# The experts' up projection as one fp32 multiplication instead of three passes over split operands

## The chip, the cores and the metric

The kernel runs on one core of one Trainium2 chip. The metric is the device time of one execution in microseconds (us), the median over several runs.

## The reference

The input `x` has 8 sequences of 256 tokens, 128 wide; a context of 64 tokens goes with each sequence. The layer is a first cross attention (16 heads of 64), then a block of causal self attention (16 heads of 8), cross attention and a mixture of experts, each with a residual and a layer norm. The change touches the mixture of experts alone, in which all eight experts are computed for all tokens:

```python
def _moe(x, rw, rb, w1, b1, w2, b2):            # E = 8, D = 128, FF = 512, K = 2
    router_weights = softmax(xf @ rw + rb)
    topw, topi = top_k(router_weights, K); topw = softmax(topw)
    combine = zeros((T, E)).at[arange(T)[:, None], topi].add(topw)
    h = gelu(einsum('td,edf->etf', xf, w1) + b1[:, None, :])      # the up projection
    eo = einsum('etf,efd->etd', h, w2) + b2[:, None, :]           # the down projection
    return einsum('etd,te->td', eo, combine)
```

## The kernel before

The work is cut into eight groups `g`, one sequence each. A group passes through four parts: L (the first cross attention), S (self attention), C (cross attention) and M (router and experts). Each part is a list of small steps with two-letter names. The table `TIMES` gives each step an offset within its part and `START` gives each part of each group a start; `pipeline()` sorts all steps by the sum into one list, `ORDER`. Every engine and the DMA queue of SyncE (SP) walk through that same list and run their share of each step, so the order on each engine is fixed, and semaphores alone set the times. Groups overlap: while group g is in M, later groups are in C, S and L. At the start only L and S steps are there to run, at the end only M steps.

Steps that matter here:

- FW (`fold`, L817): weights are folded into each other. KK and KV (L836, L843): keys and values of the first attention. LX transposes the normalised tokens, LS (L859) makes scores, and VectorE takes their maxima and shifts them (L553, L554); LP sums (L560) and GpSimd multiplies (L406); LT transposes, LV (L880) multiplies by the values; L566 adds the residual; SP transposes the tokens for S.
- SE, SV (L941, L954): self-attention scores and values. ScalarE takes the exponential (L463), GpSimd masks it (L400), TensorE multiplies, VectorE copies the result out (L531).
- WS.0 to WS.7: VectorE splits the up weights of one expert into a high and a low part, `w1_high` and `w1_low` (`split_high_low`, L719, three instructions for each 256 columns, so six for an expert: L724 masks the low bits off, L726 casts to f32r, L727 subtracts). They stand at offsets 0, 10, 20, 12074, 17816, 28929, 31439 and 42463 of their own part W. The raw weights come in two DMAs of four experts each (L287, L336) into `w1_in`, which is the memory of `hid`; the second waits until four experts are split.
- RX transposes the tokens of a group for the experts into PSUM; ScalarE copies them to `x3T` (L477); VectorE splits `x3T` into `x_high` and `x_low` (L743). RL multiplies `x3T` by the router weights; RE, RT, RG, RD on VectorE and ScalarE turn logits into the weights `comb` (L674 to L698); RC (L1098) transposes `comb` on TensorE and waits for it.
- MU.e (`up`, L1001): the up projection of expert e: four chunks of 128 hidden units, each of three matmuls of 256 tokens (high by high, high by low, low by high) added up in PSUM. Twelve TensorE instructions. ScalarE applies the GELU (L487) into `hid`.
- MD.e (`down`, L1017): the down projection, eight fp32 matmuls of 128 columns; each stands in the trace as two instructions, so sixteen. VectorE adds the result, weighted by `comb`, to the tokens (L712).

All matmuls go through one helper, so L806 is the line of nearly all of them in the profile and tile names tell them apart. An fp32 matmul appears there as two weight loads and two matmul instructions, a matmul on f32r operands as one of each.

Of the kernel before, what the change touches and what calls it, by code (L numbers as in the profile page):

```python
# [8 lines left out]
F32R = mybir.dt.float32r  # L33
U32 = mybir.dt.uint32
ALU = mybir.AluOpType
# [3 lines left out]
P = 128  # L39
# [13 lines left out]
NEG = -1.0e30  # L53
HIGH_BITS = 0xFFFFF000
RMS_EPS, LN_EPS = 1e-6, 1e-5
# [23 lines left out]
MD.7@10288 MN@12016 MO@14641  # L79
WS.0@0 WS.1@10 WS.2@20 WS.3@12074 WS.4@17816 WS.5@28929 WS.6@31439 WS.7@42463  # L80
"""
# [6 lines left out]
PART = {"K": "L", "L": "L", "S": "S", "C": "C", "R": "M", "M": "M", "W": "W"}  # L88

# [28 lines left out]
def xattn_layer_kernel(nc, x, ctx_t, wq_t, wk_t, wv_t, wo, norm_w, sa_w, ca_w, bqk, rows, router_w,  # L118
                       w1, b1, w2, b2, out):
    with ExitStack() as stack:  # L120
        def sb(name, shape, dt=F32):
            return stack.enter_context(nc.sbuf_tensor(name, shape, dt))

        def sem(name):
            return stack.enter_context(nc.semaphore(name))
# [11 lines left out]
        w2_sb = fold_w[:, :, :, :].rearrange("p a j n -> p (a j n)").rearrange("p (e c n) -> p e c n", e=E, c=FC)  # L137
        w1_high = sb("w1_high", [P, E, FF], F32R)
        w1_low = sb("w1_low", [P, E, FF], F32R)
        mF = sb("mF", [P, 2, NP, P])  # L140
# [10 lines left out]
        hid = sb("hid", [P, 2, FC, S])  # L151
        w1_in = hid[:, :, :, :].rearrange("p a c n -> p (a c n)").rearrange("p (e f) -> p e f", e=E // 2)
        xT = both(lambda a: sb("xT_" + a, [P, S]))
# [13 lines left out]
        ptc = sb("ptc", [P, 2, 4, S])  # L167
        high_bits = sb("high_bits", [P, S])
        oT = {"S": sb("oT_s", [P, 4, S]), "C": sb("oT_c", [P, 2, S])}
# [12 lines left out]
        b2_sb = sb("b2_sb", [E, D])  # L182
        x3T = sb("x3T", [P, S])
        x_high = sb("x_high", [P, 2, S], F32R)
        x_low = sb("x_low", [P, 2, S], F32R)
        comb = sb("comb", [P, G * GT, E])
# [33 lines left out]
        pads_ready = sem("pads_ready")  # L220
        w1_split = sem("w1_split")
        x_split = sem("x_split")
        consts_ready = sem("consts_ready")
# [50 lines left out]
        def _(sp):  # L274
# [11 lines left out]
            sp.dma_start(b2_sb[:, :], b2).then_inc(ld_layer, 16)  # L286
            sp.dma_start(w1_in, w1[0:E // 2].rearrange("e d f -> d e f")).then_inc(ld_w1, 16)  # L287

# [38 lines left out]
            for kind, g, i in ORDER:  # L327
                if kind == "FW":

                    wait_small_full(sp, SMALL0["FW", 0, 0] + 7)  # L330
                    wait_small_full(sp, SMALL0["FW", 0, 0] + 6)
                    sp.dma_start(w2_sb, w2.rearrange("e (c p) n -> p e c n", p=P)).then_inc(ld_w2, 16)
                if (kind, i) == ("WS", E // 2 - 1):

                    sp.wait_ge(w1_split, E // 2)
                    sp.dma_start(w1_in, w1[E // 2:E].rearrange("e d f -> d e f")).then_inc(ld_w1, 16)  # L336
                if kind in ("SF", "CF"):
                    store_parts(kind[0], g)
                if kind in ("SY", "CY"):
                    stack_parts(kind[0], g)  # L340
                if kind in ("SX", "CX"):
                    store_maxima(kind[0], g)
                if kind in ("SZ", "CZ"):
                    maxima_rows(kind[0], g)
                if kind == "MO":
                    sp.wait_ge(res_ready, g + 1)
                    sp.dma_start(out.rearrange("(t p) d -> p t d", p=P)[:, g * GT:(g + 1) * GT],
                                 xs[:, g * GT:(g + 1) * GT, :]).then_inc(out_done, 16)
# [61 lines left out]
        def _(act):  # L410
# [7 lines left out]
            def copy_small(n, dst, width):  # L418
                wait_small_full(act, n)
                nc.scalar.copy(dst, small[n % NS][:, 0:width]).then_inc(small_free[n % NS], 1)  # L420

            for kind, g, i in ORDER:
# [51 lines left out]
                if kind == "RX":  # L474
                    if g > 0:
                        act.wait_ge(x_split, g)
                    copy_small(n, x3T[:, :], S)  # L477
                if kind == "RE":
# [13 lines left out]
        def _(dve):  # L492
            steps = [0]

            def step(ins):

                steps[0] += 1
                ins.then_inc(dve_step, 1)
                dve.wait_ge(dve_step, steps[0])
# [218 lines left out]

            def split_high_low(x, high, low, done):  # L719

                cols = x.shape[1]
                for at in range(0, cols, S):
                    part = slice(at, at + S)
                    step(nc.vector.tensor_scalar(high_bits[:, :].bitcast(U32), x[:, part].bitcast(U32), HIGH_BITS, None,  # L724
                                                 ALU.bitwise_and))
                    step(nc.vector.tensor_copy(high[:, part], high_bits[:, :]))  # L726
                    last = nc.vector.tensor_tensor(low[:, part], x[:, part], high_bits[:, :], ALU.subtract)  # L727
                    if at + S < cols:
                        step(last)
                last.then_inc(done, 1)  # L730
                dve.wait_ge(done, g + 1 if done is x_split else i + 1)

            for kind, g, i in ORDER:
                a = kind[0]
                n, m = SMALL0[kind, g, i], BIG0[kind, g, i]
                if kind == "FW":
                    fold()
                if kind == "WS":
                    dve.wait_ge(ld_w1, 16 * (2 * i // E + 1))
                    split_high_low(w1_in[:, i % (E // 2), :], w1_high[:, i, :], w1_low[:, i, :], w1_split)  # L740
                if kind == "RX":
                    wait_small_free(dve, n)
                    split_high_low(x3T[:, :], x_high[:, g % 2, :], x_low[:, g % 2, :], x_split)  # L743
                if kind == "KV":
# [59 lines left out]
        def _(pe):  # L804
# [196 lines left out]
            def up(g, e, n):  # L1001

                if (g, e) == (0, 0):
                    pe.wait_ge(w1_split, E)
                    pe.wait_ge(ld_w2, 16)
                if e == 0:
                    pe.wait_ge(x_split, g + 1)
                unit = big_job(n)
                for c in range(FC):
                    part = slice(c * P, (c + 1) * P)  # L1010
                    out_ = unit[:, c * S:(c + 1) * S]
                    mm(out_, w1_high[:, e, part], x_high[:, g % 2, :], stop=False)
                    mm(out_, w1_high[:, e, part], x_low[:, g % 2, :], start=False, stop=False)
                    ins = mm(out_, w1_low[:, e, part], x_high[:, g % 2, :], start=False)
                ins.then_inc(big_full[n % NB], 1)
# [10 lines left out]
            for kind, g, i in ORDER:  # L1026
# [67 lines left out]
                if kind == "RL":  # L1094
                    wait_small_free(pe, SMALL0["RX", g, 0])
                    rows_by(n, x3T[:, :], rw_sb[:, :], E)
                if kind == "RC":
# [42 lines left out]
```

## Time and profile before

| | |
|---|---|
| runs | 561.23, 562.1 and 564.28 us, median 562.1 |
| profiled execution | span 563.1 us from first to last instruction; the page has no other time of it |
| mean granted TensorE clock | 0.976 of 2.4 GHz |
| busy share of the span | TensorE 91% (weight loads 76%), VectorE 74%, ScalarE 50%, GpSimd 19% |
| up projection | 3 x 256 matmul instructions, 128x256 each |
| down projection | 1024 matmul instructions, 128x128 each |

Busy shares are averages over stages that have different limits, and the time of a matmul in the profile includes its way through the array, so that neighbours overlap: the pace of a row of matmuls is read from start to start. In the page's chain of waits the work that ended last is followed back from the last instruction; a stretch of it on one engine is time in which that engine alone set the end.

### The profile page before, as it was taken

How to read it: one execution, taken by the hardware profiler on the slowest of the kernel's cores; microseconds unless marked ns; L12 is line 12 of the kernel's file. 1: busy time of each engine (PE TensorE's matmuls, PEld its weight loads, DVE VectorE, ACT ScalarE, POOL GpSimd, SP SyncE). 2: the span in 40 equal slices, each digit the busy share in tenths (PEclk: the TensorE clock that was granted, in tenths of full speed). 3: DMA queues.
4: the chain of work that ended last, by engine and by line, in shares of the span. 5: the costliest groups of instructions: out<-in, count | busy, mean ns of one | idle time of the engine just before them, and what ended most of it. 6: DMA issues, size and time to landing. Idle time of an engine off the chain costs nothing.

```text
span 563.1 us, 11121 instructions
## 1 busy us (share of the span) xinstructions
PE 510.2 (91%) x4336; PEld 425.3 (76%) x4336; DVE 418.7 (74%) x1041; ACT 278.9 (50%) x526; POOL 105.8 (19%) x126
## 2 busy tenths in 40 slices
PE   1988987989897999999998999999999989999895
PEld 1845755557575768997897889789788869989895
DVE  8699989788997878867688687778868676555433
ACT  1324424323551476458538745853873664464542
POOL 5313224220502211113003001300400220000000
PEclk9989999889997999999999999999999999999798
DMA  9930410141141113300430431143042102000000
GB/s 217 283 128 0 99 16 2 30 85 37 37 112 38 39 47 70 72 3 22 104 73 4 101 67 29 33 95 73 4 116 62 21 3 69 15 1 11 1 9 10
DMA packets 65075, 31.55 MB, mean 56 GB/s; under 512 B 15864, under 2 KB 62720, under 8 KB 65024
## 3 DMA queue, kind: packets, MB, share of 16 engines
q1 hardware_dynamic: 60832, 28.75, 21.1%
q10 hardware_dynamic: 4192, 2.10, 1.6%
q8 instruction: 35, 0.57, 0.4%
q14 instruction: 16, 0.13, 0.1%
HBM read 19.30 MB, written 11.53 MB: 55 GB/s over the span
## 4 chain that ended last, share of the span: by engine, by line
PE 59%; DVE 23%; issue 7%; DMA 7%; SPq 3%; ACT 1%; POOL 0%; ACTq 0%; POOLq 0%
PE small L806 31%; PE big L806 23%; PE small L853 3%; DMA ks<-k_d_S 3%; SPq L298 2%; DVE pr L554 2%; DMA pr<-wk_t 2%; DVE l0m L553 2%; DVE w_low L727 1%; PE big L991 1%; DVE l0s L560 1%; DMA k_d_S<-parts_s 1%; PE big L877 1%; DVE w_high L726 1%; DVE oT_s L531 1%
## 5 line engine op out<-in xcount | busy, mean ns | idle before, releaser
L487 ACT ACTIVATE hid<-big,b_sb 128x256 f32<-128x256 f32 x256 | 100.3, 474 | 79.0 <-PE big L806 78.7
L806 PE MATMUL small<-fold_w,hid 128*128 128x128 f32 x1024 | 127.9, 279 | 0.0
L806 PEld LDWEIGHTS small<-fold_w,hid 128*128 128x128 f32 x1024 | 121.0, 194 | 4.1 <-issue 2.4
L712 DVE SCALAR_TENSOR_TENSOR xs<-small,comb,xs 128x128 f32<-128x128 f32 x128 | 39.0, 346 | 56.5 <-PE small L806 56.3
L806 PE MATMUL big<-x_high,w_high 128*128 128x256 f32 x256 | 78.0, 305 | 0.0
L806 PE MATMUL big<-x_high,w_low 128*128 128x256 f32 x256 | 72.2, 282 | 0.0
L806 PE MATMUL big<-x_low,w_high 128*128 128x256 f32 x256 | 72.2, 282 | 0.0
L605 DVE TENSOR_REDUCE negm_s<-big 128x4 f32<-128x1024 f32 (+1 forms) x48 | 56.6, 1217 | 9.8 <-PE big L806 9.5
L463 ACT ACTIVATE pt<-big 128x768 f32<-128x768 f32 x64 | 48.4, 810 | 14.6 <-PE big L806 14.5
L400 POOL TENSOR_SCALAR_AFFINE_SELECT pt<-pt 128x512 f32<-128x512 f32 x64 | 41.3, 648 | 64.7 <-ACT pt L463 62.8
L806 PEld LDWEIGHTS big<-x_high,w_high 128*128 128x128 f32 x256 | 48.7, 190 | 4.1 <-issue 3.3
L806 PEld LDWEIGHTS big<-x_low,w_high 128*128 128x128 f32 x256 | 48.8, 191 | 0.0
L806 PEld LDWEIGHTS big<-x_high,w_low 128*128 128x128 f32 x256 | 48.7, 190 | 0.0
L806 PE MATMUL big<-ks,qs 96*128 96x512 bf16 (+1 forms) x128 | 39.1, 339 | 7.9 <-DMA ks<-k_d_S 6.8
L406 POOL TENSOR_TENSOR pr<-pr,l0s 128x1024 f32<-128x1024 f32 x16 | 30.5, 1913 | 37.6 <-DVE l0s L561 37.6
L806 PE MATMUL big<-mask_q,identb 128*128 128x256 bf16 x128 | 34.6, 286 | 0.0
L806 PE MATMUL small<-pt,vaug 128*32 128x128 f32 (+1 forms) x512 | 27.5, 337 | 5.8 <-POOL pt L400 3.0
L806 PEld LDWEIGHTS small<-vf,prT 128*128 128x128 f32 x256 | 30.0, 192 | 3.3 <-issue 2.9
L441 ACT ACTIVATE pr<-pr 128x1024 f32<-128x1024 f32 x16 | 16.9, 1056 | 30.2 <-DVE pr L554 30.2
L806 PE MATMUL big<-kf,xnT 128*128 128x512 f32 x64 | 31.4, 619 | 0.5 <-ACT xnT L420 0.5
L806 PE MATMUL small<-vf,prT 128*128 128x128 f32 x256 | 30.6, 275 | 0.2 <-DVE xs L566 0.2
L806 PEld LDWEIGHTS small<-pt,vaug 128*32 128x32 f32 x512 | 14.5, 111 | 20.0 <-issue 7.8
(182 smaller groups left out, 878.4 us busy)
## 6 DMA issues: line engine op xcount, KB each, us to landing
qs<-q_d_s SPq DMA_DIRECT2D x8, 384.0 KB, 4.5
ks<-k_d_S SPq DMA_DIRECT2D x16, 192.0 KB, 5.1
qc<-q_d_c SPq DMA_DIRECT2D x8, 384.0 KB, 4.0
hid<-w SPq DMA_DIRECT2D x2, 1024.0 KB, 9.0
q_d_s<-parts_s SPq DMA_DIRECT2D x8, 192.0 KB, 2.1
k_d_S<-parts_s SPq DMA_DIRECT2D x8, 192.0 KB, 2.2
q_d_c<-parts_c SPq DMA_DIRECT2D x8, 192.0 KB, 2.1
q_d_s<-parts_s SPq DMA_DIRECT2D x8, 128.0 KB, 2.1
```

What stands on the lines that cost most here:

```text
L298: sp.dma_start(dram[g, :, at:at + count * times, :], src).then_inc(parts_stored[a], 16)
L400: nc.gpsimd.affine_select(out=blocks, in_=blocks, compare_op=ALU.is_ge, fill=0.0, base=0, pattern=[[0, 2], [0, 2], [1, P]], channel_multip ...
L406: nc.gpsimd.tensor_tensor(pv, pv, l0s[:, i % 2, :].unsqueeze(2).broadcast_to([P, H, SC]), ALU.mult).then_inc(probs_ready, 1)
L441: nc.scalar.activation(pr[:, i % 2, :], pr[:, i % 2, :], ACT.Exp).then_inc(exp_ready, 1)
L463: nc.scalar.activation(pt[:, (2 * i + k) % 4, :, :], big[(m + k) % NB][:, :].rearrange("p (h n) -> p h n", h=2)[:, :, 0:3 * P], ACT.Exp).t ...
L487: ins = nc.scalar.activation(hid[:, i % 2, c, :], big[m % NB][:, c * S:(c + 1) * S], ACT.Gelu, bias=b1_sb[:, i * FC + c:i * FC + c + 1])
L553: step(nc.vector.reduce_max(l0m[:, t % 2, :], s, AX.X, negate=True))
L554: nc.vector.tensor_tensor(pr[:, t % 2, :].rearrange("p (h k) -> p h k", h=H), s, l0m[:, t % 2, :].unsqueeze(2).broadcast_to([P, H, SC]), A ...
L605: nc.vector.reduce_max(dst, big[n % NB][:, :].rearrange("p (h k) -> p h k", k=keys), AX.X, negate=True).then_inc(big_free[n % NB], 1)
L712: ins = nc.vector.scalar_tensor_tensor(xs[:, g * GT + t, :], small[n % NS][:, t * D:(t + 1) * D], comb[:, g * GT + t, e:e + 1], xs[:, g * ...
L806: return nc.tensor.matmul(out_, lhsT, rhs, start=start, stop=stop)
L853: ins = nc.tensor.transpose(bank[0:rows, t * P:(t + 1) * P], src, ident[:, :])
```

## The change

`up` multiplies the unsplit `w1_sb` by the unsplit `x3T`, both plain fp32: one matmul for a chunk where there were three. The WS steps, `split_high_low`, its buffers and its semaphores are gone. All eight experts' weights are loaded by one DMA in the place of the first of the two. `x3T` has two buffers, and the copy into it waits for the up projections of two groups before. Nothing else in the order changes.

```diff
-WS.0@0 WS.1@10 WS.2@20 WS.3@12074 WS.4@17816 WS.5@28929 WS.6@31439 WS.7@42463
...
-        w1_high = sb("w1_high", [P, E, FF], F32R)
-        w1_low = sb("w1_low", [P, E, FF], F32R)
+        w1_sb = sb("w1_sb", [P, E, FF])
...
-        x3T = sb("x3T", [P, S])
-        x_high = sb("x_high", [P, 2, S], F32R)
-        x_low = sb("x_low", [P, 2, S], F32R)
+        x3T = sb("x3T", [P, 2, S])
...
-            sp.dma_start(w1_in, w1[0:E // 2].rearrange("e d f -> d e f")).then_inc(ld_w1, 16)
+            sp.dma_start(w1_sb[:, :, :], w1.rearrange("e d f -> d e f")).then_inc(ld_w1, 16)
...
-                if (kind, i) == ("WS", E // 2 - 1):
-                    sp.wait_ge(w1_split, E // 2)
-                    sp.dma_start(w1_in, w1[E // 2:E].rearrange("e d f -> d e f")).then_inc(ld_w1, 16)
...
                 if kind == "RX":
-                    if g > 0:
-                        act.wait_ge(x_split, g)
-                    copy_small(n, x3T[:, :], S)
+                    if g > 1:
+                        wait_big_full(act, BIG0["MU", g - 2, E - 1])
+                    copy_small(n, x3T[:, g % 2, :], S)
...
-                if kind == "WS":
-                    dve.wait_ge(ld_w1, 16 * (2 * i // E + 1))
-                    split_high_low(w1_in[:, i % (E // 2), :], w1_high[:, i, :], w1_low[:, i, :], w1_split)
-                if kind == "RX":
-                    wait_small_free(dve, n)
-                    split_high_low(x3T[:, :], x_high[:, g % 2, :], x_low[:, g % 2, :], x_split)
...
             def up(g, e, n):
                 if (g, e) == (0, 0):
-                    pe.wait_ge(w1_split, E)
+                    pe.wait_ge(ld_w1, 16)
                     pe.wait_ge(ld_w2, 16)
-                if e == 0:
-                    pe.wait_ge(x_split, g + 1)
                 unit = big_job(n)
                 for c in range(FC):
-                    part = slice(c * P, (c + 1) * P)
-                    out_ = unit[:, c * S:(c + 1) * S]
-                    mm(out_, w1_high[:, e, part], x_high[:, g % 2, :], stop=False)
-                    mm(out_, w1_high[:, e, part], x_low[:, g % 2, :], start=False, stop=False)
-                    ins = mm(out_, w1_low[:, e, part], x_high[:, g % 2, :], start=False)
+                    ins = mm(unit[:, c * S:(c + 1) * S], w1_sb[:, e, c * P:(c + 1) * P], x3T[:, g % 2, :])
                 ins.then_inc(big_full[n % NB], 1)
```

## Rows read from the trace of the kernel before

**Rows 1.** The page, part 4: shares of the span by engine on the chain of waits.

```profile
PE 59%; DVE 23%; issue 7%; DMA 7%; SPq 3%; ACT 1%; POOL 0%; ACTq 0%; POOLq 0%
```

**Rows 2.** Windows (us): busy time by engine (instructions), granted clock, DMA share, GB/s.

```profile
core 0: us, PE busy (x) PEld busy (x) DVE busy (x) ACT busy (x) POOL busy (x), PEclk, DMA share, GB/s
30.40:34.70 4.30, 3.84 (x7) 1.70 (x8) 3.43 (x11) 0.37 (x1) 0.56 (x1) 0.60 0.14 40
225.00:448.00 223.00, 218.93 (x2055) 193.80 (x2055) 169.72 (x467) 131.99 (x261) 32.75 (x48) 1.00 0.24 55
531.00:563.00 32.00, 25.84 (x204) 25.30 (x203) 9.02 (x30) 10.64 (x28) 0.69 (x1) 0.87 0.03 9
```

**Rows 3.** Chain of waits, in order of time (start, us, what): one MU, one MD.

```profile
515.82 1.42 PE big L806 x12
517.25 1.78 PE small L806 x16
```

**Rows 4.** Timeline of TensorE, self projections (start, us, engine, line, operation, tiles, count).

```profile
155.15 1.03 PE L806 MATMUL small<-xT_s,w_s 128*128 128x256 f32 x4
156.01 0.61 PE L806 MATMUL small<-w_s,xT_s 128*128 128x128 f32 x4
```

**Rows 5.** Waits (who for whom: us in total, times, longest): TensorE for the router's weights.

```profile
PE small L853 <- DVE comb L698: 7.1, 8, 2.0
```

**Rows 6.** Timeline of all engines, 15 to 36 us: the first three weight splits.

```profile
22.51 0.29 DVE L724 TENSOR_SCALAR high_bits<-hid 128x256 uint32<-128x256 uint32 x1
...
26.30 1.94 PE L806 MATMUL small<-nF,ctxT 128*64 128x512 f32 x8
...
29.21 0.42 DVE L546 TENSOR_TENSOR xn<-xs,rstd_L 128x256 f32<-128x256 f32 x1
...
30.38 0.52 PE L853 MATMUL small<-ident,xn 128*128 128x128 f32 x2 [2.15 <-DVE vf L531]
...
31.36 4.97 PE L806 MATMUL big<-kf,xnT 128*128 128x512 f32 x8 [0.46 <-ACT xnT L420]
...
34.66 1.23 DVE L553 TENSOR_REDUCE l0m<-big 128x16 f32<-128x1024 f32 x1 [0.60 <-PE big L806]
```

**Rows 7.** Timeline of all engines, 44 to 55 us: the split WS.4.

```profile
46.05 0.29 DVE L724 TENSOR_SCALAR high_bits<-hid 128x256 uint32<-128x256 uint32 x1
...
46.70 1.88 PE L806 MATMUL big<-kf,xnT 128*128 128x512 f32 x4
...
48.28 1.22 DVE L553 TENSOR_REDUCE l0m<-big 128x16 f32<-128x1024 f32 x1
48.41 3.73 PE L806 MATMUL small<-vf,prT 128*128 128x128 f32 x32
...
53.65 0.41 PE L853 MATMUL small<-ident,xs 128*128 128x128 f32 x2 [1.50 <-DVE xs L566]
```

**Rows 8.** Timeline of all engines, 82 to 99 us: the splits WS.5 and WS.6.

```profile
82.69 0.27 DVE L724 TENSOR_SCALAR high_bits<-hid 128x256 uint32<-128x256 uint32 x1
...
92.48 0.23 DVE L724 TENSOR_SCALAR high_bits<-hid 128x256 uint32<-128x256 uint32 x1
...
93.34 1.34 POOL L400 TENSOR_SCALAR_AFFINE_SELECT pt<-pt 128x512 f32<-128x512 f32 x2 [1.01 <-ACT pt L463]
...
94.29 1.08 PE L806 MATMUL small<-nF,ctxT 128*64 128x512 f32 x4 [0.19 <-ACT xT_s L420]
...
96.90 0.42 DVE L531 COPY oT_s<-small 128x256 f32<-128x256 f32 x1
...
97.38 0.86 PE L806 MATMUL small<-pt,vaug 128*32 128x256 f32 x16 [2.01 <-DVE oT_s L531]
```

**Rows 9.** Timeline of all engines, 142 to 150 us: the split WS.7.

```profile
143.32 0.29 DVE L724 TENSOR_SCALAR high_bits<-hid 128x256 uint32<-128x256 uint32 x1
...
146.18 1.22 DVE L560 TENSOR_REDUCE l0s<-pr 128x16 f32<-128x1024 f32 x1
146.21 1.34 POOL L400 TENSOR_SCALAR_AFFINE_SELECT pt<-pt 128x512 f32<-128x512 f32 x2 [0.34 <-ACT pt L463]
...
148.29 0.86 PE L806 MATMUL small<-pt,vaug 128*32 128x256 f32 x16 [0.20 <-DVE vf L531]
```

More of the change, by code:

```diff
@@ L53 @@
 NEG = -1.0e30
-HIGH_BITS = 0xFFFFF000
 RMS_EPS, LN_EPS = 1e-6, 1e-5
@@ L86 @@
          "M": [52933, 62753, 72813, 82869, 92954, 105241, 114875, 124498],
[1 row of a table removed]
-PART = {"K": "L", "L": "L", "S": "S", "C": "C", "R": "M", "M": "M", "W": "W"}
+         }
+PART = {"K": "L", "L": "L", "S": "S", "C": "C", "R": "M", "M": "M"}
 def pipeline():
@@ L151, in xattn_layer_kernel @@
         hid = sb("hid", [P, 2, FC, S])
-        w1_in = hid[:, :, :, :].rearrange("p a c n -> p (a c n)").rearrange("p (e f) -> p e f", e=E // 2)
         xT = both(lambda a: sb("xT_" + a, [P, S]))
@@ L167, in xattn_layer_kernel @@
         ptc = sb("ptc", [P, 2, 4, S])
-        high_bits = sb("high_bits", [P, S])
         oT = {"S": sb("oT_s", [P, 4, S]), "C": sb("oT_c", [P, 2, S])}
@@ L220, in xattn_layer_kernel @@
         pads_ready = sem("pads_ready")
-        w1_split = sem("w1_split")
-        x_split = sem("x_split")
         consts_ready = sem("consts_ready")
@@ L717, in _ @@
             padding()
[L719 to L731, printed above, removed]
             for kind, g, i in ORDER:
@@ L1095, in _ @@
                     wait_small_free(pe, SMALL0["RX", g, 0])
-                    rows_by(n, x3T[:, :], rw_sb[:, :], E)
+                    rows_by(n, x3T[:, g % 2, :], rw_sb[:, :], E)
                 if kind == "RC":
```

1 row of the table START is left out of this document.

## The prediction

> **What bounds the kernel now.** I read three views in this order. First the chain of waits by engine [rows 1]: TensorE holds 59% of it, VectorE 23%. That is two regimes, so I asked for windows next [rows 2]. From 225 to 448 us TensorE is busy for 218.93 of 223 us at granted clock 1.00 and VectorE for 169.72: there TensorE's instructions set the end. In the last window, with the experts of the last group alone, it is the same with even less beside it. Third, the chain in order of time: before about 200 us it steps from VectorE instruction to VectorE instruction with DMAs between, and the weight splits are among them; after that it is TensorE but for the router's stretch in each group. In that second part an up projection (MU, 12 instructions) takes 1.42 us of the chain and a down projection (MD, 16) 1.78 us [rows 3]. So the change does two things in two places: it alters TensorE's work in the TensorE-bound part, and it takes VectorE work out of the first 150 us.
>
> **TensorE's price.** Removed per MU: 12 f32r instructions, 1.42 us, so 0.118 us each [rows 3]. Added: four fp32 matmuls of 256 columns, each two instructions, so eight. The trace has that very shape in the self projections: four such instructions start at 155.15 and the next kind starts at 156.01 [rows 4], 0.86 us, 0.215 each. Eight are 1.72 to 1.73 us. Bounds: from MD, 1.78/16 = 0.111 us for 128 columns, twice that for 256 gives 0.222 and 1.78 us for an MU; from the other side the first instruction of a row can be late, so the rows' own 0.215 may be a few thousandths high, and 1.70 us is the low end. I take 1.73, nearest to the row of the same shape: +0.31 us for each MU (+0.28 to +0.36).
>
> There are 64 MUs. MU.0 of each group stands in the order just ahead of RC, in which TensorE waits for the router's weights: eight waits, 7.1 us in all, 2.0 the longest [rows 5]. The mean of 0.9 is three times the 0.31, so these eight are hidden. The other 56 have no such wait behind them: 56 x 0.31 = +17.4 us (15.7 to 20.2).
>
> **VectorE's gain, place by place.** The eight weight splits cost VectorE at the four places where they lie on the chain 6.7 us (22.51 to 29.21 [rows 6]), 2.2 (46.05 to 48.28 [rows 7]), 2.2 and 4.4 (from 82.69, and 92.48 to 96.90 [rows 8]) and 2.9 (143.32 to 146.18 [rows 9]): 18.4 us. (WS.3, right after the first three, lies beside the first scores.) What each gives back is what is late next:
>
> - WS.0 to WS.2: without them the normalisation runs at 22.5 and VectorE then waits for TensorE, whose value matmuls (KV) only end at 26.30 + 1.94 = 28.24. The transposes of LX then start at some 28.5 instead of 30.38: 1.9 us. With it goes TensorE's idle time of 2.15 us, after which the clock fell: from 30.40 to 34.70 us the granted clock is 0.60 [rows 2], a mixture of the two levels 1.2 and 2.4 GHz, and the first scores take from 31.36 to 34.66, 3.3 us, where the same four instructions later take 1.88 [rows 7]. Between 0 and 1.4 us comes back there; I take 1.4, since most of the idle time that stood before it is gone. Together 3.3 us (1.9 to 3.3).
> - WS.4: VectorE is 2.2 us ahead, but the residual needs both LV steps, and TensorE runs these until 48.41 + 3.73 = 52.14 whatever VectorE does. The transposes of SP move from 53.65 to about 52.6: 1.0 us (0.9 to 2.2).
> - WS.5 and WS.6: the second block of self-attention values waits 2.01 us on TensorE for VectorE's copy at 96.90 [rows 8]. Without the splits it follows the KV matmuls, which end at 94.29 + 1.08, and GpSimd's mask (94.68): 95.4 instead of 97.38, 2.0 us (2.0 to 6.6).
> - WS.7: the next block of values waits for VectorE at 148.29, but GpSimd's mask before it ends at 147.55 [rows 9]; masks and key matmuls follow in the same pace. 0.5 us (0.2 to 2.9).
>
> Sum 6.8 us, between 5.0 and 18.4 + 1.4.
>
> **Edits at no cost.** The split of `x3T`, eight times half of a WS (2.2/2 = 1.1 us, by [rows 7]): in the TensorE-bound part VectorE has 53 us to spare in 223 [rows 2], and before the maxima that lead to the router's weights it waits for TensorE anyway; if that cover were gone, 8 x 1.1 = 8.8 us would be the gain, which no row suggests. The logits come up to a microsecond earlier and then stand in the same queue. The second megabyte of up weights is loaded in the first DMA: it ends some microseconds later, behind nothing that SP's queue has to start before the weights of the down projection, and nothing reads either before MU.0 of the first group, which stands behind everything in [rows 9]. SP also loses its wait for four splits; no store is queued right behind it. The new wait of ScalarE's copy in RX is for the last MU of two groups before, a whole group's time past; behind it would stand exponentials and GELUs.
>
> **What a page makes of the price.** An fp32 chunk takes 2 x 0.215 = 0.43 us against 3 x 0.118 = 0.35 for the split one [rows 3, 4]. The Trainium skill (FP8 and Floating Point Precision, TensorE Precision Notes) says that true FP32 makes four passes through the array. The trace agrees in direction, but four passes at the f32r pace would be 0.47 where the row has 0.43; by the rule alone the sum would be that of the dear rival below.
>
> **The sum.** The profiled span is 563.1 us, 1.0 above the median of the runs and inside their range; I add to the median what I add to the span. 562.1 + 17.4 - 6.8 = 572.7 us.
>
> **Rivals.**
>
> - *The early gain is whole.* If what is late next after each split is itself moved by the split before it, the four places give back all 18.4 us: 562.1 + 17.4 - 18.4 = 561.1, not slower. For it: VectorE is on the chain at each place. Against: TensorE's and GpSimd's ends named above don't depend on the split just before them. It decides from a gain of 14.6 us on; below that the result is slower by over 0.5%.
> - *Nothing comes back early.* DMA round trips and TensorE absorb the 6.8 us, as the bounds above already have them absorb two thirds of the splits: 579.5. Against: the idle times of 2.15 and 2.01 us on TensorE are released by VectorE.
> - *The dear fp32 matmul.* If each of the eight fp32 instructions costs as much as two f32r ones, 0.236 us, an MU takes 1.89, +0.47: 56 x 0.47 = 26.3, and 562.1 + 26.3 - 6.8 = 581.6. Against: the 0.215 of [rows 4], measured on the same shape. The rule of four passes, cited above, would have it so.
> - *The weight loads set the pace.* TensorE then pays 0.118 for each pair of load and matmul, however many columns: 8 x 0.118 = 0.94, -0.48 for an MU: 562.1 - 26.9 - 6.8 = 528.4. Against: 0.111 us for 128 columns and 0.215 for 256, each with one load: the pace goes by columns. The Trainium skill (Perfetto Trace Analysis, Identifying the Most-Contended Engine) has TensorE's headroom judged by the busy share of the weight loads and not of the matmuls. Here the loads are busy 193.80 of 223 us, and the change takes 256 of them away, which would speak for a gain by that rule.
>
> **Chances.** The forecast 0.70; the early gain whole 0.10; nothing back 0.12; the dear matmul 0.05; the loads 0.03. Half a per cent, 2.8 us, is about what a measurement of this kernel tells from no change: same is 559.3 to 564.9. The first rival lies there for the most part, with 0.02 to either side; the edge of the forecast adds 0.02. Faster 0.05, same 0.09, slower 0.86. The range holds the forecast and the case of nothing back, and leaves the other three out (0.18): 565 to 580. Within it the clock can move the result by some 3 us: it is 0.87 in the last window [rows 2], which begins just after TensorE's longest wait for the router's weights [rows 5], and whether a shorter wait keeps it up no row tells.
>
> **What would show it.** Eight fp32 instructions in an MU at 0.215 us from start to start, and 1.73 us on the chain; RC's waits shorter by about 0.3 us each; TensorE still on the chain in the middle with each group's period some 2.2 us longer (7 x 0.31); LX of the first group at about 28.5 us; the first MU of the first group some 7 us earlier than before. The forecast is wrong if the MU costs 1.6 us or less, or if the first MU comes over 14 us earlier.

## The result, and the profile after

The changed kernel takes 568.01 us (median of 10 executions, 566.24 to 570.65) against 563.39 (558.05 to 565.86) of the kernel before on the same chip: a ratio of 1.009, 95% interval 1.0055 to 1.0125 (taken over the executions; the two medians alone give 1.0082). It is slower, inside the range, by 4.6 us where the forecast had 10.6.

The page, part 4, of the kernel after, the chain of waits by engine (before: [rows 1]):

```profile
PE 69%; DVE 14%; issue 6%; DMA 5%; SPq 2%; ACT 2%; POOL 2%; ACTq 0%; POOLq 0%
```

Ten points of the span have gone from VectorE to TensorE. The chain in order of time, the kernel after, a down projection and an up projection in the middle of the TensorE-bound part (answers to [rows 3]):

```profile
382.48 1.79 PE small L749 x16
...
384.49 1.73 PE big L749 x8
```

Eight instructions and 1.73 us, as forecast from a self projection's row. TensorE's wait for the router's weights, in all, times, longest (answers to [rows 5]):

```profile
PE small L796 <- DVE comb L661: 4.1, 7, 1.7
```

3.0 us less over the eight groups, so 0.4 a group: the longer first up projection of a group takes up time in which TensorE stood waiting before. Now windows of the kernel after, columns as in [rows 2]:

```profile
22.00:60.00 38.00, 35.48 (x205) 23.91 (x206) 30.06 (x44) 15.53 (x23) 9.04 (x6) 1.00 0.32 95
67.20:72.00 4.80, 4.30 (x21) 2.89 (x22) 2.14 (x3) 0.00 (x0) 1.76 (x1) 0.64 0.02 3
169.60:174.40 4.80, 4.32 (x25) 3.85 (x26) 4.02 (x8) 1.67 (x3) 0.69 (x1) 0.64 0.51 112
225.00:448.00 223.00, 220.17 (x1859) 187.24 (x1859) 156.09 (x440) 129.79 (x254) 31.24 (x48) 1.00 0.22 53
531.00:565.00 34.00, 27.80 (x190) 25.61 (x190) 10.24 (x36) 12.32 (x32) 1.38 (x2) 0.97 0.03 9
562.80:565.00 2.20, 0.00 (x0) 0.00 (x0) 0.02 (x1) 0.00 (x0) 0.00 (x0) 0.50 0.20 60
```

In the middle TensorE is still the bound (220.17 of 223 us). What I had not expected stands in the clock column. From 531 us on it is 0.97 where before it was 0.87, and in the front it is 1.00 where [rows 2] have 0.60 for 30.40 to 34.70. The low clock in the last 2.2 us (last line) costs TensorE nothing, as it has no instruction left there. While it works, only two stretches of the kernel after are left in which the clock is a mixture of its two levels, 1.2 and 2.4 GHz. More windows of the kernel before:

```profile
98.40:102.40 4.00, 4.00 (x32) 1.59 (x33) 2.40 (x4) 1.51 (x2) 2.75 (x3) 0.57 0.00 0
122.40:126.40 4.00, 4.00 (x17) 1.64 (x15) 3.58 (x4) 0.00 (x0) 0.90 (x1) 0.57 0.00 0
170.40:174.40 4.00, 3.71 (x18) 2.53 (x17) 2.15 (x4) 0.26 (x1) 2.83 (x2) 0.57 0.00 0
180.00:184.80 4.80, 3.77 (x22) 3.31 (x21) 4.66 (x10) 1.38 (x2) 0.37 (x1) 0.64 0.48 106
528.80:536.00 7.20, 7.20 (x35) 6.75 (x34) 1.83 (x9) 2.17 (x6) 0.69 (x1) 0.53 0.01 2
559.60:563.00 3.40, 0.00 (x0) 0.00 (x0) 1.15 (x4) 0.00 (x0) 0.00 (x0) 0.50 0.13 39
```

One at 1.2 GHz for its whole length reads 0.50; (1 - clock) times the length is the full-clock time that is missing. That is 1.7 us in each of the first four and 3.4 in the fifth; with the 1.7 of 30.40 to 34.70 the kernel before misses 12.0 us while TensorE works, and the kernel after 2 x 1.7 = 3.4. (The last line, again behind TensorE's last instruction, is left out of both.) What TensorE did just ahead of three of these, from its timeline in the kernel before (the bracket is its idle time and what ended it):

```profile
121.68 0.28 PE L806 MATMUL big<-ks,qs 96*128 96x256 bf16 x1 [2.65 <-DMA ks<-k_d_S]
...
170.30 0.28 PE L806 MATMUL big<-ks,qs 96*128 96x256 bf16 x1 [1.37 <-DMA ks<-k_d_S]
...
528.11 0.38 PE L853 MATMUL small<-ident,comb 128*8 128x128 f32 x2 [2.00 <-DVE comb L698]
```

The stretches at 30 and 98 us begin behind the 2.15 us of [rows 6] and the 2.01 us of [rows 8]. In the kernel after these places look so:

```profile
28.08 0.41 PE L796 MATMUL small<-ident,xn 128*128 128x128 f32 x2
...
91.96 0.86 PE L749 MATMUL small<-pt,vaug 128*32 128x256 f32 x16
...
531.03 0.38 PE L796 MATMUL small<-ident,comb 128*8 128x128 f32 x2 [1.70 <-DVE comb L661]
```

No idle time at the first two, 1.70 in place of 2.00 at the third, and no fall of the clock behind any. These three places are 6.8 of the 12.0 us. The others are not so plain. Ahead of the first scores of groups 1 and 2 (122 and 170 us) the waits of 2.65 and 1.37 us are 1.20 and 1.32 in the kernel after, without a fall behind them: the second is hardly shorter. The stretch at 180 us, behind two waits of 1.08 and 1.02, has its like at 170 in the kernel after. And the one at 67 us there is new: it stands behind 2.55 us ahead of the first scores of group 0, where the kernel before waits 2.76 and no fall follows.

The span can be cut at the transposes of the combination weights (RC) of the first and of the last group. "Filled" are the two kernels f1 and f2 of the experiments below.

| stretch | before, after (us) | difference | both filled (us) | difference | forecast |
|---|---|---|---|---|---|
| to the first RC | 201.66, 190.33 | -11.33 | 194.21, 188.96 | -5.25 | -6.8 |
| first to last RC | 326.45, 340.70 | +14.25 | 327.05, 340.69 | +13.64 | +17.4 (both) |
| last RC to the end | 34.99, 34.07 | -0.92 | 31.84, 34.05 | +2.21 | |
| span | 563.1, 565.1 | +2.0 | 553.1, 563.7 | +10.6 | +10.6 |

### The profile page after: what moved, and what is told of

Read it like the earlier page. It is cut to its first block, busy times and chain, and to the rows that moved or that the text cites. A ratio compares the mean times of both kernels' runs of the same rounds, so it can differ in the third digit from the quotient of the medians.

```text
span 565.1 us, 10513 instructions
## 1 busy us (share of the span) xinstructions
PE 522.2 (92%) x4080; PEld 424.5 (75%) x4080; DVE 392.5 (69%) x969; ACT 279.2 (49%) x526; POOL 105.2 (19%) x126
## 4 chain that ended last, share of the span: by engine, by line
PE 69%; DVE 14%; issue 6%; DMA 5%; SPq 2%; ACT 2%; POOL 2%; ACTq 0%; POOLq 0%
PE small L749 34%; PE big L749 29%; PE small L796 3%; DMA ks<-k_d_S 3%; DMA pr<-wk_t 2%; SPq L265 1%; PE big L934 1%; PE big L820 1%; ACT pt L426 1%; DVE negm_s L568 1%; DMA k_d_S<-parts_s 1%; DVE pr L517 1%; DVE l0m L516 1%; DVE oT_s L494 1%; POOL pt L363 1%
## 5 line engine op out<-in xcount | busy, mean ns | idle before, releaser
L749 PE MATMUL small<-fold_w,hid 128*128 128x128 f32 x1024 | 126.2, 277 | 0.0
L749 PE MATMUL big<-x3T,w_sb 128*128 128x256 f32 x512 | 123.2, 383 | 0.0
L749 PEld LDWEIGHTS big<-x3T,w_sb 128*128 128x128 f32 x512 | 92.2, 190 | 14.0 <-issue 3.3
L749 PE MATMUL big<-kf,xnT 128*128 128x512 f32 x64 | 30.1, 597 | 0.5 <-ACT xnT L383 0.5
L356 POOL TENSOR_TENSOR rstd_C<-var_C,mhalf 128x2 f32<-128x2 f32 x8 | 5.5, 691 | 131.8 <-DVE var_C L596 131.8
L749 PE MATMUL big<-qs,ks 100*128 100x256 bf16 (+1 forms) x256 | 26.8, 246 | 1.0 <-ACT pt L426 0.5
L749 PEld LDWEIGHTS small<-pt,vaug 128*32 128x32 f32 x512 | 14.3, 109 | 17.4 <-issue 7.8
L749 PEld LDWEIGHTS big<-ks,qs 96*128 96x128 bf16 x128 | 12.9, 101 | 17.2 <-DMA ks<-k_d_S 7.3
L749 PEld LDWEIGHTS big<-qs,ks 100*128 100x128 bf16 x256 | 19.5, 98 | 6.5 <-issue 3.4
```

The costliest lines, as they stand in the source:

```text
L749: return nc.tensor.matmul(out_, lhsT, rhs, start=start, stop=stop)
```

## The experiments

Each batch ran on a chip of its own. The kernel before took 563.39 us in the result above and 563.61, 562.87 and 563.81 in the three batches, so a difference taken across them can be off by about 1 us.

**First batch: parts of the change.** The kernel before took 563.61 us on this chip (23 executions, 556.12 to 566.56).

*Token split kept (e3).* Into dead tiles:

```diff
                 if kind == "RX":
+                    wait_small_free(dve, n)
+                    split_high_low(x3T[:, g % 2, :], x_high[:, g % 2, :], x_low[:, g % 2, :], x_split, g + 1)
```

> The changed kernel with the split of the tokens alone kept (into buffers that nothing reads, MU.0 waits for it). Theory: the split of the tokens is hidden in every group, 568.0 us, no difference. Rival (it stands on the way to the router's weights): 8 x 1.1 = 8.8 us more, 576.8 us, with RC's waits longer by 1.1 us each.

567.17 us (565.20 to 570.07), ratio to the kernel before 1.0107 (1.007 to 1.0144): the changed kernel's own time. Its first and last RC stand at 190.35 and 531.03 us, as in the changed kernel. The token split was hidden.

*All splits kept beside the fp32 multiplication (e2).*

```diff
+                if kind == "WS":
+                    dve.wait_ge(ld_w1, 16)
+                    split_high_low(w1_sb[:, i, :], w1_high[:, i % 2, :], w1_low[:, i % 2, :], w1_split, i + 1)
```

> The changed kernel with all splits of weights and tokens done as before, into buffers that nothing reads, and waited for as before: the price without the gain. Theory A: 56 x 0.31 = 17.4 us over before, 580.8 us (and 12.8 over the changed kernel), less what a shorter stay at the low clock gives. Rival B (price as forecast less 6): 574.8 us, 6.8 over the changed kernel. Under both MU.0 of the first group at about 199 us.

580.92 us (580.49 to 581.05), ratio 1.0312 (1.0269 to 1.0354). From the first to the last RC it takes 340.67 us, as the changed kernel: all of the splits' cost lies ahead of the first RC (204.49 against 190.33 us). But part of it is this experiment's own. The splits now wait for the one transfer of 2 MB, and TensorE's timeline shows it:

```profile
34.20 0.66 PE L825 MATMUL small<-ident,xn 128*128 128x128 f32 x2 [6.11 <-DVE vf L503]
```

The kernel before is there at 30.38 [rows 6], so 3.8 us are the transfer's, and the early gain can't be read from this run. That its time meets the expected 580.8 is luck.

*Three passes without any split (e1).* The low parts are left out.

```diff
-                    ins = mm(unit[:, c * S:(c + 1) * S], w1_sb[:, e, c * P:(c + 1) * P], x3T[:, g % 2, :])
+                    for k in range(3):
+                        ins = mm(unit[:, c * S:(c + 1) * S], w1_r[:, e, c * P:(c + 1) * P],
+                                 x_r[:, g % 2, :], start=(k == 0), stop=(k == 2))
```

> Three f32r passes for each chunk as before, but nothing is split: ScalarE rounds the up weights (eight copies at the old places of the splits) and the tokens once, and all three passes use the rounded operands, so the low parts are left out. This is the change's gain without its price. Theory A (the two profiles: first up projection 10.9 us earlier, price 2.15 us a group): about 11 us faster than before, 552.5 us against 563.4, MU.0 of the first group at 187 to 189 us, group period 48.6 us. Rival B (the gain is the 6.8 us of the forecast and the rest of the profile's 10.9 is chance): 556.6 us, MU.0 at about 192.

555.96 us (553.64 to 557.74), ratio 0.9872 (0.9827 to 0.9916): by time the rival's 556.6 and not 552.5, though the first up projection, at 189.25 us, is nearer to the first theory's 187 to 189. First RC at 192.09 us, near the changed kernel's 190.33 (here ScalarE's copies wait for the one transfer of w1, and TensorE waits 2.92 us for ScalarE ahead of the first scores, at 30.69); from there to the last RC 327.6 us, near the 326.45 of before. So the two halves of the change are separate: the front belongs to the splits, the 13 us after it to the fp32 multiplication.

*The splits in strips at VectorE's idle places (e8).* The kernel before, with 16 strips of 256 columns:

```diff
-WS.0@0 WS.1@10 WS.2@20 WS.3@12074 WS.4@17816 WS.5@28929 WS.6@31439 WS.7@42463
+WS.0@9607 WS.1@9608 WS.2@9609 WS.3@9610 WS.4@12600 WS.5@19500 WS.6@26440 WS.7@26445
+WS.8@31467 WS.9@31500 WS.10@33000 WS.11@37600 WS.12@42545 WS.13@42800 WS.14@48800 WS.15@51000
```

> The kernel before, whole and with three passes, but the eight weight splits are cut into sixteen strips of 256 columns (1.1 us each) and these are put where VectorE idles for 0.5 us or more in the trace of the changed kernel. Theory A (what the splits cost is their place): most of the 11 us come back, some 2 us stay for strips longer than their gap: 554.5 us. Rival (VectorE's work counts wherever it stands, it is the engine that bounds the first 190 us): 560 us or more.

560.30 us (559.30 to 563.12), ratio 0.9954 (0.9925 to 0.9982): a small gain, and the rival's number. The front is early to 50 us and then loses it; the first RC is at 201.49. One of the new waits, from TensorE's timeline of this run:

```profile
72.73 0.39 PE L807 MATMUL big<-ks,qs 96*128 96x512 bf16 x1 [2.29 <-DVE negm_s L605]
```

A strip ahead of the maxima keeps a PSUM buffer from coming free. And a stretch at low clock follows there (72.8 to 76.8 us), as behind others of its waits.

This left a question. By e1 the early gain is about as large as forecast, and from the first RC on the changed kernel takes 13.1 + 2.1 = 15.2 us more than e1, where the forecast has 17.4; and yet the changed kernel is only 4.6 us slower. The executions list a mean granted clock each, and the kernel before took 556.12 us at 0.991, 558.98 at 0.989, 561.4 at 0.982 and 563.6 at 0.979, while the changed kernel ran at 0.986 to 0.994. So the second batch asks: does the clock fall because of TensorE's idle times, and is that where the forecast's 6 us went?

**Second batch: the clock.** The kernel before took 562.87 us on this chip. The fills are multiplications that nobody reads, into a PSUM buffer that TensorE takes over next anyway:

```diff
+            def fill(unit, count):
+                for _ in range(count):
+                    mm(unit[:, 0:2 * P].rearrange("p (h k) -> p h k", h=2), identb[:, :],
+                       mask_q[:, :].unsqueeze(1).broadcast_to([P, 2, P]))
...
                 if kind == "RC":
+                    if g == G - 1:
+                        fill(big_job(BIG0["MU", g, 1]), 12)
                     pe.wait_ge(comb_ready, g + 1)
```

*The kernel before, filled (f1).*

> The kernel before, with dead TensorE multiplications (mask by identity, 256 columns of bfloat16) put where TensorE stands idle for 1 to 2.8 us: 12 ahead of the first transposes of group 0 (idle 2.15 us), 16, 10 and 8 ahead of the first scores of groups 0, 1 and 2 (2.76, 2.65, 1.37), 12 ahead of the values of group 0 (2.01), 6 ahead of the first cross output's transposes (1.02) and 12 ahead of the last group's combination weights (2.00); the splits stay. Theory clock (the stretches at 1.2 GHz follow TensorE's idle gaps of about 2 us, and the changed kernel gained by having fewer of them): the stretches at 30, 98, 122, 170 and 528 us, which lost 1.70 us each and the last 3.42, go; mean clock 0.99 or more; 554 to 558 us, so 565 to 568 of the changed kernel is about 10 above it. Rival (the clock falls for its own reasons): clock 0.98 and 563.4 us as before; the fills lie in idle time and cost nothing.

555.04 us (554.76 to 557.85), ratio 0.9872 (0.983 to 0.9915), every execution at a clock of 0.996 or 0.997. TensorE's timeline at two of the places ([rows 8] had 2.01 us idle, the last group's wait 2.00):

```profile
94.30 1.48 PE L806 MATMUL big<-mask_q,identb 128*128 128x256 bf16 x12
96.37 0.86 PE L806 MATMUL small<-pt,vaug 128*32 128x256 f32 x16 [0.59 <-DVE oT_s L531]
...
519.11 1.48 PE L806 MATMUL big<-mask_q,identb 128*128 128x256 bf16 x12
...
521.26 0.38 PE L858 MATMUL small<-ident,comb 128*8 128x128 f32 x2 [0.66 <-DVE comb L698]
```

The waits end as they did, the idle time is filled, and the windows of this run show the clock (columns as in [rows 2]):

```profile
25.00:194.00 169.00, 153.06 (x1169) 108.05 (x1167) 154.77 (x293) 69.60 (x103) 49.27 (x48) 1.00 0.23 58
194.00:518.00 324.00, 314.73 (x2919) 278.32 (x2920) 232.17 (x667) 190.97 (x385) 43.05 (x61) 1.00 0.21 48
515.00:549.00 34.00, 31.21 (x268) 30.18 (x266) 12.37 (x55) 15.94 (x38) 1.08 (x2) 1.00 0.02 5
549.00:553.10 4.10, 0.00 (x0) 0.00 (x0) 1.45 (x4) 0.00 (x0) 0.30 (x1) 0.50 0.11 32
```

No stretch at the low level is left while TensorE works; the last line is behind its last instruction. 76 dead instructions made the kernel 7.8 us faster. That the low clock came with the idle times is shown by this run: nothing but the fills was changed, and all six stretches are gone. In the last part, where TensorE is on the chain throughout, the whole price of one fall is seen: 34.99 us from the last RC to the end, and 31.84 here, 3.15 us for the 3.4 that the clock withheld.

*The changed kernel, filled (f2).*

> The changed kernel with the same fills where it still stands idle: 16, 10 and 8 ahead of the first scores of groups 0, 1 and 2 (2.55, 1.20, 1.32 us), 6 ahead of the first cross output's transposes (1.02) and 12 ahead of the last group's combination weights (1.70). Theory clock: its two stretches at 1.2 GHz (67 and 170 us, 1.70 us lost in each) go; mean clock 0.996 or more; 564.6 us, some 9 to 10 above the filled kernel before: the change's own cost, with both at the same clock. Rival: 568.0, and 4.6 above the other.

566.91 us (565.82 to 569.03), ratio 1.0079 (1.0048 to 1.0109), clock 0.997 or 0.998 in six of nine executions and 0.992 or 0.993 in three: 11.9 above f1 by the medians, 10.6 by the profiled spans, and not the rival's 4.6. With the clock held up the change costs about what the forecast has without its 1.4 us of clock, 12.0. The gain from the fills was overestimated: 1.1 us (from 568.01 on another chip) and not 3.4. The two stretches that went lie in the front, where TensorE is one of several on the chain; the first RC came 1.37 us earlier (188.96 for 190.33).

*The changed kernel, its last combination weights delayed (f3).*

```diff
                 if kind == "RD":
+                    if g == G - 1:
+                        for k in range(2):
+                            nc.vector.tensor_tensor(dead[:, k, :, :], group(g), group(g), ALU.add)
                     router_combine(g)
```

> The changed kernel with two dead additions of 0.42 us on VectorE ahead of the last group's combination weights, so that TensorE's wait for them grows from 1.70 to about 2.55 us. Theory clock: right behind that wait a stretch at 1.2 GHz comes, as in the kernel before (2.00 us idle, then 3.4 to 6.9 us at 1.2 GHz, 1.70 to 3.42 us lost): 568.0 + 0.85 + 1.7 to 3.4 = 570.6 to 572.3 us. Rival: the wait alone, 568.9 us.

568.91 us (566.70 to 570.38). By the median this is the rival's number, and the spread is too wide to tell the two apart. The profiled execution does it, TensorE's timeline and the windows around it:

```profile
532.33 0.38 PE L800 MATMUL small<-ident,comb 128*8 128x128 f32 x2 [2.36 <-DVE comb L662]
```

```profile
528.00:532.40 4.40, 2.04 (x12) 1.49 (x11) 3.65 (x23) 2.49 (x5) 0.00 (x0) 1.00 0.00 0
532.80:536.80 4.00, 4.00 (x13) 2.76 (x12) 1.22 (x7) 1.08 (x4) 0.69 (x1) 0.57 0.01 4
536.80:560.00 23.20, 23.20 (x162) 21.83 (x163) 5.57 (x18) 10.08 (x26) 0.00 (x0) 1.00 0.02 6
```

A wait of 2.36 us in place of 1.70 brought the fall back, 1.7 us. From there to the end it takes 35.67 us, 1.60 more than the changed kernel. That it comes in every execution is not shown: three of the six are at a clock of 0.987 to 0.990 and take 569.75 to 570.38 us, three at 0.992 to 0.994 and take 566.70 to 568.06.

*Three passes, split in another way (f4).* ScalarE's copy into the f32r tile makes the high part, and VectorE only subtracts; filled as f2.

```diff
+                if kind == "WS":
+                    act.wait_ge(ld_w1, 16 * (2 * i // E + 1))
+                    nc.scalar.copy(w1_high[:, i, :], w1_in[:, i % (E // 2), :]).then_inc(w1_round, 1)
...
-                    split_high_low(w1_in[:, i % (E // 2), :], w1_high[:, i, :], w1_low[:, i, :], w1_split)
+                    low_part(w1_in[:, i % (E // 2), :], w1_high[:, i, :], w1_low[:, i, :]).then_inc(w1_split, 1)
```

> Three f32r passes as before, but the high parts come from a ScalarE copy into the f32r tile (rounding by the write) and VectorE does only the subtraction (0.43 us a strip in place of 1.0); the fills of the changed kernel as well. Early theory (what the splits cost is VectorE's time in the front): the first groups run as in the run without splits, the router's first combination weights at some 192 us, 553 to 557 us. Rival (the 16 subtractions and 8 ScalarE copies are as much in the way as the splits were): 559 to 561 us, as with the splits moved.

556.64 us (554.93 to 558.49), ratio 0.9887 (0.9844 to 0.993). By time that is the first number; the first RC, at 196.62, is not as early as it wanted. Two idle times were left: 2.62 us ahead of the second block of values (to 92.84 us), which was not filled here, and 2.39 us ahead of the first scores of group 2 (to 165.43), where the fill was too short. The clock at the two:

```profile
92.80:96.80 4.00, 3.96 (x28) 1.62 (x28) 2.83 (x5) 1.51 (x2) 1.35 (x3) 0.57 0.00 0
164.80:168.80 4.00, 3.37 (x18) 2.48 (x18) 1.23 (x1) 0.00 (x0) 1.55 (x1) 0.57 0.00 0
```

**Third batch: where the early gain lies.** By f1 and f2 the front was 4.5 us shorter by the first self-attention transposes and hardly more after, where the forecast had 2.9 there and 2.5 later. Both of the next kernels are f2 with some splits kept, and w1 in two transfers, so that e2's wait for 2 MB doesn't come in. Each also has 12 of f1's fills where its splits bring a wait back: g1 ahead of the first transposes, g2 ahead of the second block of values. The kernel before took 563.81 us on this chip, f2's had 562.87.

```diff
+WS.0@0 WS.1@10 WS.2@20
```

> The changed kernel with the fills (566.91 us; its first combination weights are transposed at 188.96 us), and with the first three experts' splits kept in the front on VectorE, into tiles that nobody reads; w1 comes in two transfers of 1 MB, the first of which they wait for. By the forecast's size of the front (1.9 us without the clock): first combination weights at 190.9, 568.8 us. By the two filled kernels' traces (first self-attention transposes 52.99 and 48.48 us): the front is worth 4.5 us: 193.5, 571.4 us.

568.81 us (567.52 to 571.10): 1.9 more than f2, the forecast's 568.8, not 571.4. (Less the 0.9 us between the chips it would be 1.0.)

```diff
+WS.3@12074 WS.4@17816 WS.5@28929 WS.6@31439 WS.7@42463
```

> The changed kernel with the fills, and with the splits of experts 3 to 7 kept at their places on VectorE, into tiles that nobody reads; w1 in two transfers. By the forecast's sizes (1.0 for WS.4, 2.0 for WS.5 and 6, 0.5 for WS.7): first combination weights 3.5 us later, at 192.5, and 570.4 us. By the two filled kernels' traces (a lead of 4.51 us at the first self-attention transposes, of 5.25 at the first combination weights): 0.8 us later, at 189.8, and 567.7 us.

571.47 us (569.59 to 573.21): 4.6 more than f2 (3.6 by the same measure), nearer to the forecast's 3.5 than to 0.8. The transposes for the first self attention (xs) and the first RC (comb) in TensorE's timeline of g1, then of g2, then of f2:

```profile
51.14 0.41 PE L827 MATMUL small<-ident,xs 128*128 128x128 f32 x2 [0.43 <-issue]
...
194.62 0.38 PE L827 MATMUL small<-ident,comb 128*8 128x128 f32 x2 [0.87 <-DVE comb L670]
```

```profile
50.57 0.41 PE L827 MATMUL small<-ident,xs 128*128 128x128 f32 x2 [1.50 <-DVE xs L538]
...
193.50 0.39 PE L827 MATMUL small<-ident,comb 128*8 128x128 f32 x2 [0.48 <-DVE comb L670]
```

```profile
48.48 0.41 PE L801 MATMUL small<-ident,xs 128*128 128x128 f32 x2 [0.43 <-issue]
...
188.96 0.38 PE L801 MATMUL small<-ident,comb 128*8 128x128 f32 x2 [0.87 <-DVE comb L661]
```

So WS.0 to WS.2 cost 2.7 us at the xs transposes, and WS.3 with WS.4 2.1: the 4.5 of f1 was both, and I had read it as the first three alone. At the first RC g2 is 4.5 us behind f2, at the same clock (0.998), so WS.5 to WS.7 cost another 2.5 there. (g1's profiled first RC, 5.7 us later than f2's, has a fall of the clock at 163 to 171 us in it, behind a wait of 2.10 us.) Added, the two runs' 6.5 us are more than the 5.25 between f1 and f2. Some of it may overlap, and some may be the chips'; the runs don't tell.

*The splits of f4 in e8's places, filled (g3).* Strips and slots as in e8, the two operations of f4, and f4's fills (10 in place of 8 for group 2).

> Three f32r passes with the high parts rounded by ScalarE's copy and only the subtraction on VectorE, both in 16 strips at places where VectorE is idle (those of the run with moved splits), and the fills. If the early gain and the short passes can be had together: first combination weights at 188 to 191 us, 550 to 553 us. Rival (the strips are in the way wherever they stand): 555 to 557 us, no better than the kernel before with the fills (555.04).

557.58 us (555.67 to 558.72), ratio 0.9877 (0.9847 to 0.9907): the rival, and no better than f1. The strips are in the way there too (first RC at 196.92 us). The fastest kernel with no part left out is f1, the kernel before with its idle times filled, at 555.04 us, with f4 1.6 behind.

## Why the prediction was right in direction and 4.7 us too high

- **TensorE's price: right for one up projection, 1.5 us too high in all.** 1.73 us on the chain for an up projection, as taken from the self projection. Behind the first RC lie 63 of the 64: 63 x 0.31 = 19.5 us. TensorE's waits for the router's weights there add up to 4.59 us in f1 and 2.32 in f2, which takes off 2.3, and f1 waits 0.7 us for `ks` where f2 doesn't: 16.5. The filled kernels differ by 13.64 + 2.21 = 15.9 from the first RC to the end, so some 0.6 us are not accounted for. The forecast, 17.4, hid eight of 64 and had no other wait that shrinks.
- **The signs: right.** The period of a group is 2.14 us longer (50.76 for 48.62, fourth to fifth RC; 2.04 in the mean of the seven; forecast 2.2), the first transposes stand at 28.08 us (forecast 28.5), and the first up projection comes 10.9 us earlier (187.90 for 198.81), which is more than the 7 expected and already has the clock in it (5.2 between f1 and f2).
- **The token split at no cost: right** (e3).
- **The early gain without the clock: right in size, in part by luck.** 5.4 of the 6.8 us were VectorE's and GpSimd's work; f1 and f2 have 5.25. But they have 4.5 of it by the first self-attention transposes, where 2.9 stood, and 0.7 after, where 2.5 stood: two errors that cancel. Taken alone, the front's splits cost 1.9 us by g1's time (2.7 at those transposes). WS.3, put at nothing because it lies beside the first scores, is worth something together with WS.4: 2.1 us at 50 us, where 1.0 stood. WS.5 to WS.7 cost the 2.5 us of the forecast (g2). "The early gain is whole" (18.4) and "nothing comes back" are both out.
- **The step that failed: the clock.** The forecast gave it back 1.4 us, at 30 us alone, and put the rest down as some 3 us that no row tells. But for two more places a row stood there. [Rows 8] hold an idle time of 2.01 us that the prediction itself takes away, and behind it the clock fell as it had behind the 2.15 us of [rows 6]; the last window's 0.87 was on record, and the 2.0 us ahead of it in [rows 5]. (Of the 4.1 us withheld in that window 1.7 lie behind TensorE's last instruction and cost it nothing.) For 122, 170 and 180 us no row was shown. The kernel before missed 12.0 us of full-clock time in its profiled execution and the kernel after 3.4; the pair of spans differs by +2.0 and, with the idle times filled in both, by +10.6. By the medians it is +4.6 and +11.9, so some 7 us are the clock's. Without any clock the forecast would have read 17.4 - 5.4 = +12.0, which is what the medians of the filled kernels give. That their spans give the recorded +10.6 is a coincidence: there a price 1.5 us lower stands in the place of 1.4 us of clock.
- **The time before.** I set the span, 563.1, beside the median of times, 562.1, and called it 1.0 above. A time is 1.7 to 1.8 us longer than its span here (564.82 for a span of 563.1 in one execution), so the profiled execution was some 2.7 above the median. It was one with more of the low clock than most: 0.976, and 31 of the 48 executions of the three batches have more. So its rows showed more such stretches than the median is likely to have.
- **The chances.** By their own parts "same" comes to 0.08 and "slower" to 0.87, a hundredth off what was stated.

What stays open is which wait brings a fall. In these traces a fall follows, among others, waits of 1.94 (g3), 1.96 (e8), 2.00, 2.01, 2.15 and 2.65 (before), 2.10 (g1), 2.36 (f3), 2.55 (after) and 2.62 us (f4). One also follows 1.37 us (before, at 170 us) and 1.35 (e8, at 169 us), and two waits in a row of 1.08 and 1.02 us (before at 180 us, after at 170). None follows the 1.70 of the kernel after or 1.84 of g2. But none follows the 1.99 us ahead of the last RC in e1 and e8 either, nor the 2.46 (e1) and 2.76 us (before) ahead of the first scores, nor the same two waits of 1.07 and 1.02 us in e2 (at 184 us). So the length of one wait doesn't decide alone. The spread of one kernel's times (558.05 to 565.86 us for the kernel before) would fit with waits that bring a fall in some executions and not in others; that it comes from them was shown only in so far as it shrank in f1.

## What to carry to other kernels

When a change shortens or fills an idle time of TensorE, look up the granted clock in the microseconds behind it: here waits of about 2 us were mostly followed by 1.7 to 3.4 us of withheld work, as much again as the wait, and the change cost 10.6 to 11.9 us at a full clock, of which the fewer falls gave some 7 back. Compare two kernels with their clock held up in both (dead multiplications in the waits are enough) before concluding what an edit is worth; and where the waits can't be removed, the fill can itself be a gain: 7.8 us of 563 for the kernel before, but only 1.1 of 568 for the one after. A price per instruction can be had from another stage of the same kernel with the same shape, and it held to a hundredth of a microsecond.

## What was not expected of the hardware

The granted clock of one kernel on one core differs between executions, and the time with it: 556.12 us at a mean of 0.991 and 563.6 at 0.979 for the kernel before, 554.76 to 555.63 at 0.996 to 0.997 for five of six executions of f1.

Dead work on TensorE made a kernel faster: 1.48 us of it in a wait of 2.0 us took 3.15 us off the last part (34.99 to 31.84).
